# Block inverses in 16x16 pieces on GpSimd, and indirect transfers of a token block spread over two layers

### Which function is being tuned?

```python
# layer norm, then gated linear attention with a delta rule, 8 heads of 128
M = jnp.einsum('bhnid,bhnjd->bhnij', wk_beta, wk) * L_mask
M = jnp.where(strict_lower, M, jnp.float32(0.0))
A = solve_triangular(eye + M, jnp.broadcast_to(eye, M.shape), lower=True)
v = A @ v
wk_cumdecay = A @ (wk_beta * dec_exp)
...
def step(S, inp):
    attn = jnp.einsum('bhid,bhjd->bhij', rk_i, wk_i) * L_i
    v_new = v_i - wkcd_i @ S
    o_i = rk_i * jnp.exp(dec_i)[..., None] @ S + attn @ v_new
    S_new = S * jnp.exp(dec_i[..., -1])[..., None, None] + jnp.einsum('bhcd,bhce->bhde', wk_i * dw, v_new)
...
# layer norm, then a mixture of 4 experts; each token goes to the expert of its largest logit
top_expert = jnp.argmax(logits, axis=-1)
h1 = jax.nn.relu(jnp.einsum('blh,hf->blf', x, We1[e]) + be1[e])   # 1024 -> 4096
oe = jnp.einsum('blf,fh->blh', h1, We2[e]) + be2[e]               # 4096 -> 1024
```

### What does the change do?

1. The diagonal blocks that are inverted by substitution are 16x16, and GpSimd does it (`pool_subst`), four chunks in one piece: 14 steps of a multiply and an add, each waiting for the one before. VectorE's substitution is gone.
2. TensorE gets one more level, 16x16 to 32x32 (`pe_y16`, `pe_t16`), with a masked copy and two additions on VectorE for each chunk (`dve_t16`).
3. The order of TensorE, VectorE and ScalarE programs is changed to fit: the block inverse of the next four chunks is taken in the third chunk of a group and not in the fourth; ahead of the chunk loop the rows and matrices of chunks 4 and 5 come after the first chunk's inverse. One xn buffer less, a second l1 buffer.
4. In the expert part GpSimd issues the two token gathers one at a time ahead of weight gathers 2 and 4 of the first layer; the two scatters behind weight gathers 0 and 1 of the second layer, the bias gathers behind 2 and 3.

```diff
+def pool_subst(nc, eng, k, g):
+    w = k.wf.rearrange("p (a i j) -> p a i j", a=2, j=16)
+    m = diag16(k.xs)
+    s = 32 * g
+    eng.wait_ge(k.sem.s_dx, g + 1)
+    if g > 0:
+        eng.wait_ge(k.sem.s_wb, g)
+    nc.gpsimd.memset(k.cs, 0.0).then_inc(k.sem.s_dw, 1)
+    nc.gpsimd.tensor_copy(w, m).then_inc(k.sem.s_dw, 1)
+    eng.wait_ge(k.sem.s_dw, s + 2)
+    nc.gpsimd.memset(k.wf.rearrange("p (a x) -> p a x", a=2)[:, :, 0:256:17], 1.0).then_inc(k.sem.s_dw, 1)
+    for j in range(14, 0, -1):
+        r = 15 - j
+        i = s + 3 + 2 * (14 - j)
+        t = k.tmp[:, 0:2 * r * j].rearrange("p (a i c) -> p a i c", a=2, c=j)
+        eng.wait_ge(k.sem.s_dw, i)
+        nc.gpsimd.tensor_tensor(t, w[:, :, j + 1:, j:j + 1].broadcast_to([128, 2, r, j]),
+                                m[:, :, j:j + 1, 0:j].broadcast_to([128, 2, r, j]), ALU.mult).then_inc(k.sem.s_dw, 1)
+        eng.wait_ge(k.sem.s_dw, i + 1)
+        nc.gpsimd.tensor_tensor(w[:, :, j + 1:, 0:j], w[:, :, j + 1:, 0:j], t, ALU.add).then_inc(k.sem.s_dw, 1)
+    eng.wait_ge(k.sem.s_dw, s + 31)
+    nc.gpsimd.memset(k.xs, 0.0).then_inc(k.sem.s_dw, 1)
...
     (prog_gpsimd, ahead of the chunks)
     pool_kdw(nc, eng, k, 0)
+    pool_subst(nc, eng, k, 0)
...
     (prog_gpsimd, chunk n)
+        if n % 4 == 1 and n < 12:
+            pool_subst(nc, eng, k, n // 4 + 1)
...
     (prog_gpsimd, experts)
     for b in range(NB):
-        if b + 1 < NB:
-            if b >= 2:
-
-                eng.wait_ge(d_y(k, (b + 1) % 3), 32 * ((b - 2) // 3 + 1))
-            eng.wait_ge(k.sem.s_be2, b + 1)
-            if b >= 1:
-                eng.wait_ge(k.sem.s_relu, 32 * b)
-            gather_tokens(nc, eng, k, dr, b + 1, last_token, last_bias)
         for c in range(8):
             if b + 1 < NB:
+                if c in (2, 4):
+                    eng.wait_ge(k.sem.s_h1, 32 * b + 4 * c + 2)
+                    if b >= 2:
+                        eng.wait_ge(d_y(k, (b + 1) % 3), 32 * ((b - 2) // 3 + 1))
+                    gather_rows(nc, eng, k, dr, b + 1, c // 2 - 1, last_token)
                 eng.wait_ge(k.sem.s_h1, 32 * b + 4 * c + 4)
...
-            if c == 0 and b > 0:
-                eng.wait_ge(k.sem.s_y, 4 * b)
-                scatter_tokens(nc, eng, k, out_d, b - 1, last_token)
         for c in range(8):
+            eng.wait_ge(k.sem.s_g2f, 8 * b + c + 1)
             if b + 1 < NB:
-                eng.wait_ge(k.sem.s_g2f, 8 * b + c + 1)
...
+            if c < 2 and b > 0:
+                eng.wait_ge(k.sem.s_y, 4 * b)
+                scatter_rows(nc, eng, k, out_d, b - 1, c, last_token)
+            if c == 2 and b + 1 < NB:
+                eng.wait_ge(k.sem.s_be2, b + 1)
+                gather_bias2(nc, eng, k, dr, b + 1, last_bias)
+            if c == 3 and b + 1 < NB:
+                if b >= 1:
+                    eng.wait_ge(k.sem.s_relu, 32 * b)
+                gather_bias1(nc, eng, k, dr, b + 1, last_bias)
...
     (prog_tensor, chunk n, m = n + 1; x2T of n - 1 between them is not shown)
-        pe_vnew(nc, eng, k, n)
         if n + 10 < NCH:
             pe_xnT(nc, eng, k, n + 10)
         if more:
             pe_kT(nc, eng, k, m)
+        pe_vnew(nc, eng, k, n)
...
-            pe_y32(nc, eng, k, m)
+            pe_y16(nc, eng, k, m)
...
+            pe_t16(nc, eng, k, m)
+        pe_proj(nc, eng, k, n, 0)
+        if more:
+            pe_y32(nc, eng, k, m)
+        pe_proj(nc, eng, k, n, 1)
+        if more:
             pe_t1u1(nc, eng, k, m)
-        pe_proj(nc, eng, k, n, 0)
...
+def pe_y16(nc, eng, k, n):
     eng.wait_ge(k.sem.s_ins, n + 1)
     pe_clear(eng, k, W3)
+    m, t = hv(k.mnT[n % 6]), k.tb[n % 2].rearrange("p (h q s) -> p h q s", h=8, q=4)
+    for h in range(H):
+        mm = nc.tensor.matmul(k.pk[W3][:, h * 64:(h + 1) * 64].rearrange("p (q s) -> p q s", q=4), m[:, h, :], t[:, h, :, 0:16], start=True, stop=True)
+    mm.then_inc(k.sem.s_y16, 1)
...
-def dve_subst(nc, eng, k, g, hi, lo):
...
-    for j in range(hi, lo - 1, -1):
-        r = 31 - j
-        t = k.tmp[:, 0:r * j].rearrange("p (i c) -> p i c", c=j)
-        nc.vector.tensor_tensor(t, w[:, j + 1:, j:j + 1].broadcast_to([128, r, j]), m[:, j:j + 1, 0:j].broadcast_to([128, r, j]), ALU.mult)
-        eng.drain()
-        op = nc.vector.tensor_tensor(w[:, j + 1:, 0:j], w[:, j + 1:, 0:j], t, ALU.add)
-        eng.drain()
...
+def dve_t16(nc, eng, k, n):
+    v = nc.vector
+    q4 = lambda a: a.rearrange("p (h q s) -> p h q s", h=8, q=4)
+    y, t, u = q4(k.y16)[:, :, :, 0:16], q4(k.tb[n % 2])[:, :, :, 0:16], q4(k.ub[n % 2])[:, :, :, 16:32]
+    pw, pb = q4(k.pf(W3)), q4(k.pf(B))
+    eng.wait_ge(k.sem.s_y16, n + 1)
+    for hh in range(2):
+        a, b = 4 * hh, 4 * hh + 4
+        op = v.tensor_tensor(y[:, a:b], pw[:, a:b], k.m16.rearrange("p (q s) -> p q s", q=4)[:, None, :, :].broadcast_to([128, 4, 4, 16]), ALU.mult)
+    op.then_inc(k.sem.s_y16v, 1)
+    eng.wait_ge(k.sem.s_t16, n + 1)
+    v.tensor_tensor(t, pb, t, ALU.add).then_inc(k.sem.s_t16v, 1)
+    eng.wait_ge(k.sem.s_u16, n + 1)
+    v.tensor_tensor(u, pw, u, ALU.add).then_inc(k.sem.s_u16v, 1)
```

More of the change, by code:

```diff
@@ L40, in host_constants @@
             selc[part * 24 + 16 + h, h] = 1.0
+    m16 = np.zeros((128, 4, 16), dtype=np.float32)
+    for q in range(4):
+        m16[32 * q + 16:32 * q + 32, q, :] = 1.0
+    c["c_m16"] = m16.reshape(128, 64)
     c["c_sel"] = np.concatenate([selc, selr], axis=1)
@@ L159, in alloc @@
     k.xnT = bf(8 * 2052).rearrange("p (k t) -> p k t", k=8)
-    k.xn = [bf(1024) for _ in range(12)]
+    k.xn = [bf(1024) for _ in range(11)]
     k.mnT = [bf(1024) for _ in range(6)]
@@ L163, in alloc @@
     k.xin = [fl(1024) for _ in range(3)]
[L164 to L167, removed]
+    k.cs = bf(1056)
+    k.xs = bf(1056)
+    k.wf = fl(512)
+    k.tmp = fl(112)
     k.uc, k.tc = bf(1024), bf(1024)
     k.l2 = [fl(512) for _ in range(2)]
-    k.l1 = fl(512)
+    k.l1 = [fl(512) for _ in range(2)]
     k.tb = [bf(1024) for _ in range(2)]
-    k.y32, k.y64 = bf(1024), bf(1024)
+    k.y16, k.y32, k.y64 = bf(1024), bf(1024), bf(1024)
+    k.m16 = bf(64)
     k.attn = [bf(1024) for _ in range(2)]
@@ L366, in prog_gpsimd @@
     eng.dma_start(k.sel, dr["c_sel"][:]).then_inc(k.sem.d_gc, 16)
+    eng.dma_start(k.m16, dr["c_m16"][:]).then_inc(k.sem.d_gc, 16)
     g.memset(k.epsc[:, 0:1], 1e-5)
@@ L371, in prog_gpsimd @@
     g.memset(k.rq, 0.0)
-    for t in (k.tb[0], k.tb[1], k.ub[0], k.ub[1], k.y32, k.y64, k.S, k.Sb[0], k.zb):
+    for t in (k.tb[0], k.tb[1], k.ub[0], k.ub[1], k.y16, k.y32, k.y64, k.S, k.Sb[0], k.zb):
         g.memset(t, 0.0)
@@ L410, in prog_gpsimd @@
     last_token, last_weight, last_bias = eng.to_reg(2047), eng.to_reg(4095), eng.to_reg(511)
-    gather_tokens(nc, eng, k, dr, 0, last_token, last_bias)
+    for u in range(2):
+        gather_rows(nc, eng, k, dr, 0, u, last_token)
+    gather_bias1(nc, eng, k, dr, 0, last_bias)
+    gather_bias2(nc, eng, k, dr, 0, last_bias)
     for b in range(NB):
-        if b + 1 < NB:
-            if b >= 2:
-                eng.wait_ge(d_y(k, (b + 1) % 3), 32 * ((b - 2) // 3 + 1))
-            eng.wait_ge(k.sem.s_be2, b + 1)
-            if b >= 1:
-                eng.wait_ge(k.sem.s_relu, 32 * b)
-            gather_tokens(nc, eng, k, dr, b + 1, last_token, last_bias)
         for c in range(8):
             if b + 1 < NB:
+                if c in (2, 4):
[3 more added lines that the diff above has]
+                    gather_rows(nc, eng, k, dr, b + 1, c // 2 - 1, last_token)
                 eng.wait_ge(k.sem.s_h1, 32 * b + 4 * c + 4)
@@ L425, in prog_gpsimd @@
                                              bounds_check=last_weight, oob_is_err=False).then_inc(d_w1(k, c), 16)
-            if c == 0 and b > 0:
-                eng.wait_ge(k.sem.s_y, 4 * b)
-                scatter_tokens(nc, eng, k, out_d, b - 1, last_token)
         for c in range(8):
+            eng.wait_ge(k.sem.s_g2f, 8 * b + c + 1)
             if b + 1 < NB:
-                eng.wait_ge(k.sem.s_g2f, 8 * b + c + 1)
                 nc.gpsimd.indirect_dma_start(out=k.w2f(c), out_offset=None, in_=dr["we2t"][:], in_offset=rows_at(k.widx_u[:, b + 1, c:c + 1]),
                                              bounds_check=last_weight, oob_is_err=False).then_inc(d_w2(k, c), 16)
+            if c < 2 and b > 0:
[8 more added lines that the diff above has]
+                gather_bias1(nc, eng, k, dr, b + 1, last_bias)
     eng.wait_ge(k.sem.s_y, 4 * NB)
-    scatter_tokens(nc, eng, k, out_d, NB - 1, last_token)
+    for u in range(2):
+        scatter_rows(nc, eng, k, out_d, NB - 1, u, last_token)
     for slot in range(3):
@@ L464, in pool_kdw @@
         eng.wait_ge(k.sem.s_su, 2 * (n - 1))
[L465 to L472, removed]
+    nc.gpsimd.tensor_tensor(hv(k.kdw[n % 2]), hv(k.xn[n % 11]), sc_kind(k, 0, n), ALU.mult).then_inc(k.sem.s_kdw, 1)
@@ new lines, in diag16 @@
+def diag16(a):
```

(132 more changed lines are left out.)

24 lines of the change are left out of this document (5 added, 19 removed).

### What does the profiler show before the change?

The page is one execution under the profiler, slowest core; times in us unless marked ns, Lnnn a source line. Parts: engine busy times, 40 slices in busy tenths (PEclk is TensorE's granted clock), DMA queues, the critical chain, the costliest instruction groups (busy, mean ns, idle before and its releaser), DMA issues.

```text
span 1414.4 us, 22080 instructions; the slowest of 8 cores (1393.1 to 1414.4 us)
## 1 busy us (share of the span) xinstructions
PE 1045.9 (74%) x7804; PEld 701.9 (50%) x7804; DVE 492.3 (35%) x1140; ACT 482.6 (34%) x940; POOL 372.4 (26%) x352
## 2 busy tenths in 40 slices
PE   1415645567676776876099989898989989898995
PEld 0303423344454444544075656566575656566572
DVE  5675466856874676444301010110101010110100
ACT  2203533266445544562040413223140413223140
POOL 3101222203321221220234232324233232323200
PEclk9966777779868977997599999999999999999998
DMA  5605465436764001107471996599321998101000
GB/s 123 120 1 104 47 89 86 72 67 90 108 96 66 31 31 36 55 31 205 162 243 44 226 209 145 124 187 215 99 48 37 201 201 162 47 1 46 1 3 0
DMA packets 49656, 136.59 MB, mean 97 GB/s; under 512 B 23008, under 2 KB 23952, under 8 KB 41360
## 3 DMA queue, kind: packets, MB, share of 16 engines
q0 software_dynamic: 39472, 94.28, 37.1%
q1 hardware_dynamic: 10080, 40.91, 9.1%
HBM read 427.80 MB, written 36.72 MB: 328 GB/s over the span
## 4 chain that ended last, share of the span: by engine, by line
PE 58%; DVE 17%; ACT 8%; issue 7%; DVEq 3%; DMA 3%; another core or an unknown queue 2%; ACTq 1%; POOL 0%; SPq 0%; POOLq 0%
PE pq L841 23%; PE pq L857 21%; PE pq L743 5%; DVE arena L1139 3%; DVE arena L1137 3%; DMA x2d<-arena 2%; ACT arena L1517 2%; DVE arena L993 1%; ACT arena L1521 1%; DVE arena L1106 1%; DVE arena L1114 1%; DVE arena L1165 1%; ACT arena L1493 1%; PE pq L810 1%
## 5 line engine op out<-in xcount | busy, mean ns | idle before, releaser
L841 PE MATMUL pq<-arena 128*128 128x256 bf16 x2816 | 335.2, 284 | 45.4 <-issue 22.6
L841 PEld LDWEIGHTS pq<-arena 128*128 128x128 bf16 x2816 | 284.6, 102 | 96.6 <-issue 51.1
L1443 ACT ACTIVATE arena<-pq,arena 128x256 bf16<-128x256 f32 x352 | 165.6, 474 | 462.1 <-PE pq L841 413.1
L857 PE MATMUL pq<-arena 128*128 128x512 bf16 x1408 | 309.0, 379 | 0.0
L857 PEld LDWEIGHTS pq<-arena 128*128 128x128 bf16 x1408 | 136.9, 98 | 159.0
L1344 DVE COPY arena<-pq 128x1024 bf16<-128x1024 bf16 x22 | 15.2, 692 | 522.9 <-PE pq L870 522.9
L432 POOL DMA_INDIRECT arena<-we2t,widx_u x80 | 79.1, 989 | 206.1 <-PE pq L857 206.1
L424 POOL DMA_INDIRECT arena<-we1t,widx_u x80 | 79.7, 996 | 196.1 <-PE pq L841 170.2
L458 POOL TENSOR_TENSOR arena<-arena 128x1024 bf16<-128x1024 bf16 x16 | 31.4, 1962 | 291.2 <-PE pq L676 275.2
L743 PE MATMUL pq<-arena 128*128 128x512 bf16 x256 | 79.0, 464 | 0.1
L983 DVE TENSOR_TENSOR arena<-pq,arena 128x512 f32<-128x512 f32 x44 | 27.3, 683 | 127.1 <-PE pq L857 127.1
(11 more groups left out here) (208 smaller groups left out, 1370.5 us busy)
## 6 DMA issues: line engine op xcount, KB each, us to landing
arena<-x SPq DMA_DIRECT2D x29, 512.0 KB, 4.0
x2d<-arena SPq DMA_DIRECT2D x16, 513.0 KB, 7.5
w1b<-we1t POOLq DMA_DIRECT2D x16, 512.0 KB, 14.7
w2b<-we2t POOLq DMA_DIRECT2D x16, 512.0 KB, 15.0
arena<-w1b SPq DMA_DIRECT2D x8, 1024.0 KB, 18.8
arena<-w2b SPq DMA_DIRECT2D x8, 1024.0 KB, 8.2
arena<-wwT POOLq DMA_DIRECT2D x1, 2048.0 KB, 21.6
arena<-woT POOLq DMA_DIRECT2D x1, 2048.0 KB, 18.0
```

The costliest lines, as they stand in the source:

```text
L841: mm = nc.tensor.matmul(pk[i % 3][:, 0:256], k.w1(c)[:, kc, fi * 128:(fi + 1) * 128], k.xhT(b % 2)[:, kc, :], start=(kc == 0), stop=(kc == ...
L857: mm = nc.tensor.matmul(pk[4 + u * 2 + jh][:, 0:512], k.h1(c * 4 + fs)[:, u * 128:(u + 1) * 128], k.w2(c)[:, fs, jh * 512:(jh + 1) * 512], ...
L1443: s.activation(k.h1(f), k.pk[(b * 32 + f) % 3][:, 0:256], AF.Relu, bias=k.be1g(b % 2)[:, f:f + 1]).then_inc(k.sem.s_relu, 1)
```

### How fast was the old version?

| what | before |
|---|---|
| time, median of 3 runs | 1421.05 us |
| time of the profiled execution | 1416.31 us |
| its span, slowest core | 1414.4 us |
| spans of the eight cores | 1393.1 to 1414.4 us |
| TensorE busy | 1045.9 us (74%) |
| VectorE busy | 492.3 us (35%) |
| ScalarE busy | 482.6 us (34%) |
| GpSimd busy | 372.4 us (26%) |
| first projection of a chunk (L743) starts at | 169.63 us |
| first-layer tiles (L841) run from | 707.2 us |

### What was expected?

It took the attention as bound by the chain through VectorE and the experts as slowed by late ReLUs that stop TensorE. 18 us ahead of the loop, 20 in it and 35 in the experts sum to 73 off: 1348 us, range 1308 to 1392.

### Faster or slower?

Faster: a run takes 2.5% less time than it did.

The changed kernel takes 1385.7 us (median of four runs) against 1420.72 us: the ratio is 0.9746, 95% interval 0.9704 to 0.9788, about 35 us off. On another chip the ratio was 0.9679 (0.9657 to 0.9701). Ratios leave out runs in which one die was disturbed; medians don't.

The account below looks back on a forecast made before the run.

Parts of the forecast that it names:

- Ahead of the loop: Attention before the chunk loop: GpSimd does the first substitution group beside VectorE's other work, 15 to 22 us a group; 18 us off.
- The loop: Attention's chunk loop: 60 us of substitution leave VectorE's chain, the added level costs 32 to 45 us; net 20 us off.
- 60 us of substitution off: Chunk loop: the substitution's multiplies and adds inside the loop leave the chain through VectorE, 60 us off.
- 32 to 45 us for the added level: Chunk loop: masked copy and two additions, about 2.1 us, with matmul hops up to 3 us a chunk over 15 chunks.
- The experts: Expert part: spreading GpSimd's burst of seven indirect transfers removes most of TensorE's 45.4 us idle before the first layer; 35 us off.
- The strongest way to the other side: GpSimd's small operations over 1 us each, 35 us a group; experts' stall follows the transfers; about 1430 us; chance of slower 0.06.

### Why was the prediction right in its direction and wrong in its size?

I forecast 73 us off, 1348 us; it was 35 us, 1385.7 us. Two terms were too small, and the third, the largest, had the wrong sign on the core that sets the time.

**Ahead of the loop, 18 us forecast, 28.5 us measured on core 2.** I expected GpSimd to do the first group of substitutions beside VectorE's other work in 15 to 22 us. The mechanism held. In the kernel before TensorE, ScalarE and GpSimd did nothing from 84.17 to 110.0 us on core 5, while VectorE substituted; now GpSimd's group takes 16.5 us, from 71.90 to 88.37 us, and VectorE goes on at 71.94 us. From the start of the group to the first projection it is 85.3 us before and 68.3 us after on core 5, 17 us off and near the forecast. The rest, 12.3 us, is that the group starts earlier, in the new order ahead of the loop. I had not priced that, and no run separates it. Leaving the added level out moved the first projection by another 6.6 us (140.8 to 134.2).

**The loop, 20 us forecast, 40.4 us measured.** The prediction counted two things, 60 us of substitution off and 32 to 45 us for the added level. The level was right at its upper end: with its matmuls, copy and additions left out the loop took 399.3 us instead of 444.3, so 45 us. What failed is that the sum had no term for the changed place of the output projection. With the projection alone put back behind the 32-level step, in TensorE's program and in VectorE's, the loop took 479.4 us instead of 446.8 on the same chip, so its new place gives 33 us. The remainder, 40.4 + 45 - 33 = about 52 us, is left for the substitution and the rest; it was not measured alone, and the chain's 60 us is near it. The order was in the diff, and in the chain of the kernel before the projection starts right behind two small copies of 0.42 and 0.44 us and the matmuls that wait for them.

**The experts, 35 us off forecast, 44.5 us more measured on core 2.** This is the step that failed, and the main cause of the small gain. The prediction looked at core 5 alone, where TensorE stopped at the head of each block while GpSimd issued seven indirect transfers in a row, and it took most of that off for spreading them. (It counted five of the seven as moved; in the diff it is six.) The stops did go: TensorE's waits of 44.5 us on core 5 before the first layer (22.6 us for "issue" and 21.9 us for a ReLU) are no longer in the trace. But the sum put the new place of the bias gathers at nothing. At a change of expert the weight gathers are real transfers, and GpSimd's gathers landed in the order of their issue: a bias gather took 2.4 us at best, and 51.6 us behind twelve real weight gathers, landing 1.1 us after the last of them. The change issues the bias gather some 13 us before the first ReLU needs it and no longer a block ahead. ScalarE then waits up to 54.5 us, and TensorE with its three PSUM banks stands 98.9 us in all on core 2 and 63.9 us on core 5, where the kernel before lost 50.6 and 21.5 us to late tokens. With only the two bias gathers moved back to the head of the block, the same changed kernel took 1336.04 us, on a chip where the kernel before takes 1433.22 us (ratio 0.9308, against 0.9746 and 0.9679 for the change as it is, on two other chips), and no engine waited for a bias. With only the new issue order on the old attention it took 1445.28 us on that chip, ratio 1.007 (1.0048 to 1.0092). Between these two runs core 2's experts went from 735.3 to 702.5 us, 33 us for the place of the bias gathers. (The attention differs between the two; a third run on that chip, with the new attention but without the added level and with the biases late, took 734.6 us for them.) Waits for late tokens, 56.4 us, are left then.

The Trainium skill bears on this: "DMA: Bandwidth & Descriptors", section "Two DMAs through the same engine are not ordered", says that within one queue of one DMA engine descriptors start in order. The trace agrees: the bias gather took 2.4 us at best and 51.6 us behind the weights.

**The core that sets the time.** On core 5 the whole came to 74.4 us off, near the forecast's 73 by luck: 71.6 us of it are the attention's, for which 38 were forecast, and only 2.8 us the experts', for which 35 were. The time is that of core 2, which had no stops to lose before and has the longest waits at a change of expert after. Why its waits are longer than core 5's stays open. A forecast from the slowest core's rows holds for the kernel only if no other core takes its place.

**The strongest way to the other side** was that GpSimd's small operations take over 1 us each and that the stops follow the transfers to where they go, for about 1430 us. Neither came: the operations took 0.23 to 0.43 us in the first group, and no stops of that kind are in the trace after.

### What carries over to other kernels?

A transfer that lands only behind large ones has to be issued as far ahead as all of them take together, not as far as it takes itself: give small, urgently needed gathers their place ahead of the bulk, even if they are then issued long before they are needed. When a change spreads a burst, ask of each transfer what stands in front of it at its new place in the worst block, and look at the cores that don't show the stall to be cured. A change of program order is a term of the sum: where a long matmul group can stand over a chain of small copies it is worth up to what the chain takes, 33 us over 15 chunks here.

### What did the runs show of the hardware?

The gathers that GpSimd issues landed in the order of their issue: in the changed kernel, at the three changes of expert, the bias gather landed 0.1 to 1.1 us after the weight gather issued just ahead of it, 40 to 52 us after its own issue.

The stops at the head of a block, with the burst of seven indirect transfers, fell on one die only, and on which one was not the same on two chips: in the kernel before cores 4 to 7 on the first (44.5 us on core 5, none on core 2), in the changed kernel with the old issue order cores 0 to 3 on the other (45.7 us on core 3, none on cores 4 to 7). Spreading the transfers took them away; with only the bias gathers back at the head, waits for a ReLU of 3.5 to 17.7 us returned on cores 0 to 3. Which transfer of the burst does it, and by what, stays open: moving the scatters alone was not tried.

Small operations on GpSimd took far more than their elements: 0.23 us for 28 elements a partition and 0.37 to 0.42 us for 112, where 1024 took 1.96 us. A step of a multiply and an add is 0.8 us at 28 elements and about 1.1 us at 112, with its waits.
